# FFN-up with unsplit f32 weights, an explicit prologue order, and compressed entries kept in core order until they are turned

**Trace summary.** How to read it: one execution, slowest core, us unless ns; L and a number is a source line. 1 busy time by engine, 2 the same in 40 slices (tenths; PEclk the granted TensorE clock), 3 DMA queues, 4 the chain that set the end, 5 groups by cost and what they waited for, 6 DMA issues and landing times.

```text
span 358.5 us, 6863 instructions; the slowest of 8 cores (355.5 to 358.5 us)
## 1 busy us (share of the span) xinstructions
PE 303.5 (85%) x2110; PEld 238.9 (67%) x2110; DVE 262.8 (73%) x889; ACT 232.6 (65%) x618; POOL 215.1 (60%) x279
## 2 busy tenths in 40 slices
PE   7424693697699999799999999989898999989984
PEld 7302471255488778586778787868777788868863
DVE  2678417668979998897696867888878879774451
ACT  1342114659588868695887767868796778875550
POOL 2383427988988877879466546676665445631230
PEclk9656597889999999999999999999999999999999
DMA  6992000911220020013000100030000000000000
GB/s 187 304 341 95 0 0 6 331 76 33 85 60 0 3 61 0 2 58 122 0 2 0 61 0 3 29 91 1 2 2 2 0 2 3 1 2 15 3 15 29
DMA packets 6291, 18.15 MB, mean 51 GB/s; under 512 B 592, under 2 KB 2640, under 8 KB 5744
## 3 DMA queue, kind: packets, MB, share of 16 engines
q1 hardware_dynamic: 6256, 17.73, 15.5%
HBM read 17.20 MB, written 0.52 MB: 49 GB/s over the span
## 4 chain that ended last, share of the span: by engine, by line
PE 54%; DVE 24%; ACT 10%; issue 7%; DMA 3%; POOL 1%; SPq 0%; DVEq 0%; ACTq 0%; POOLq 0%
PE proj L1074 14%; PE context L1156 11%; PE proj L1253 8%; PE score L1074 5%; PE turn L1141 5%; PE proj L1243 4%; DVE prob L855 4%; PE turn L1186 3%; DMA wst<-wqkv 3%; DVE wof L895 2%; PE proj L1111 2%; DVE ss L800 2%; DVE y L795 2%; DVE ctx_f L822 2%; ACT pt L670 2%
## 5 line engine op out<-in xcount | busy, mean ns | idle before, releaser
L469 POOL TENSOR_SCALAR prob<-prob,rden 128x256 f32<-128x256 f32 x64 | 31.0, 485 | 84.4 <-DVE rden L865 76.5
L670 ACT ACTIVATE pt<-turn 128x512 f32<-128x512 f32 (+1 forms) x64 | 34.5, 539 | 42.1 <-PE turn L1141 42.1
L444 POOL TENSOR_TENSOR rot<-y,tabc 128x512 f32<-128x512 f32 x36 | 46.1, 1279 | 21.4 <-DVE y L795 15.2
L855 DVE SCALAR_TENSOR_TENSOR prob<-marked,es 128x224 f32<-128x224 f32 (+3 forms) x64 | 46.7, 730 | 0.0
L1156 PE MATMUL context<-pt,cvf 128*128 128x128 f32 x192 | 33.1, 281 | 9.0 <-DVE ctx_f L822 5.1
L1156 PEld LDWEIGHTS context<-pt,cvf 128*128 128x128 f32 x192 | 28.8, 190 | 17.3 <-ACT pt L670 8.7
L1156 PE MATMUL context<-pt,vf 128*128 128x128 f32 x256 | 39.0, 275 | 0.0
L621 ACT ACTIVATE prob<-sloc,nm,rq 128x256 f32<-128x256 f32 x64 | 38.0, 594 | 0.0
L429 POOL TENSOR_TENSOR wcl<-wst,wch 128x512 f16<-128x512 f32 x24 | 28.3, 1184 | 11.7 <-ACT wch L560 11.7
L1141 PE MATMUL turn<-cs,prob 128*128 128x128 f32 x224 | 34.9, 273 | 0.0
L1156 PEld LDWEIGHTS context<-pt,vf 128*128 128x128 f32 x256 | 33.7, 192 | 0.0
(11 more groups left out here) (156 smaller groups left out, 875.6 us busy)
## 6 DMA issues: line engine op xcount, KB each, us to landing
wst<-wqkv SPq DMA_DIRECT2D x12, 512.0 KB, 6.0
qkb_in<-qkb SPq DMA_DIRECT2D x8, 256.0 KB, 2.6
wof<-wo SPq DMA_DIRECT2D x1, 2048.0 KB, 12.5
stage<-w1t SPq DMA_DIRECT2D x1, 1024.0 KB, 14.7
stage<-w3t SPq DMA_DIRECT2D x1, 1024.0 KB, 18.6
stage<-w2t SPq DMA_DIRECT2D x1, 1024.0 KB, 7.0
sml<-small SPq DMA_DIRECT2D x1, 840.5 KB, 12.8
w2f<-tables SPq DMA_DIRECT2D x1, 528.0 KB, 11.2
```

Source lines behind the costliest of these rows:

```text
L444: pool.tensor_tensor(to, of, over_heads(tabc[:, tab, :]), ALU.mult).then_inc(rot_parts, 1)
L469: pool.tensor_scalar(prob[:, h, C:W], prob[:, h, C:W], rden[:, h, 1:2], 1.0, ALU.mult, ALU.mult).then_inc(p_ready, 1)
L670: act.activation(pt[:, i, 0:cols], T[i][:, 0:cols], ACT.Copy).then_inc(pt_ready, 1)
L855: dve.scalar_tensor_tensor(prob[:, h, 0:ns], marked[:, i, 0:ns], 0.5 * PICKED, es[:, i, 0:ns], ALU.is_ge, ALU.mult, accum_out=den[:, i, 0: ...
```

**Timings so far.**

- device time, median of 3 runs: 361.28 us (360.98 to 361.84)
- the profiled execution's own time: 360.63 us
- its span, slowest core (all eight: 355.5 to 358.5): 358.5 us
- PE busy: 303.5 us, 85%
- DVE busy: 262.8 us, 73%
- ACT busy: 232.6 us, 65%
- POOL busy: 215.1 us, 60%
- DMA: 18.15 MB
- chain that ended last, by engine: PE 54%, DVE 24%, ACT 10%, issue 7%, DMA 3%

**Task.**

```python
xn = layernorm(x)                                  # x: (4, 1024, 256)
# attention, 16 heads of 128
q  = rope(rmsnorm(xn @ Wq + bq) * qn_w)
w  = softmax((xn @ Wcmp + bcmp).reshape(B, 256, 4))       # four rows to one entry
ent = einsum('bcr,bcrh->bch', w, xn.reshape(B, 256, 4, 256))
ck = rope(rmsnorm(ent @ Wk + bk) * kn_w);  cv = ent @ Wv + bv
top = top_k(causal(q @ ck.T), 8);  ctx_sparse = softmax(top) @ cv[chosen]
lk = rope(rmsnorm(xn @ Wlk + blk) * kn_w); lv = xn @ Wlv + blv
ctx_local = softmax(window_128(q @ lk.T)) @ lv
s = (ctx_sparse + ctx_local) * 0.5 @ Wo + bo
# FFN
hidden = fwht(silu(xn @ W1.T) * (xn @ W3.T))              # 1024 wide
g = silu(hidden @ W2.T)
return x + s * g
```

**Change tried.** FFN-up multiplies W1 and W3 as loaded, in f32, with f32 query rows `xqf`; the f16 pairs of both weights and the instructions that made them are gone. Five of its sixteen jobs are in the prologue, eleven in steps 1 to 21; W2's load, its butterflies, Hadamard and FFN-down move to later steps, and `hid` holds both halves. Query rows come straight from TensorE, by a product with an identity or a zero matrix (`keep`, `next`). The compressed entries stay in the order in which the core holds its rows: each tile's product writes 32 columns of its own, and the order is put right when keys and values are turned, by a permutation (`natural`). The prologue is written out engine by engine, and the loads are reordered and cut.

```diff
-CS, CS_COLS = layout((("ident", P), ("column", C), ("had", P), ("mine", 2), ("entry", NT)))
+CS, CS_COLS = layout((("ident", P), ("keep", P), ("next", P), ("group", CT), ("had", P), ("natural", C // P * C)))
...
-VSTEP = (1, 2, 6, 10, 14)
+VSTEP = (2, 3, 6, 10, 14)
 SPLIT_HI = {(0, 0): -12, (0, 1): -11, (1, 0): -14, (1, 1): -13, (2, 0): -6, (2, 1): -5}
-START, LAST = -10, TILES + LAG_PV + 1
+START, LAST = -1, TILES + LAG_PV + 1
 PROJ, TURN, VAL, HAD, FFU, DOWN, WOUT = range(7)
 HALVES = 2
 HW = OWN // HALVES
 HT = HW // P
-STEPS = {HAD: (22, 23, 24, 25), DOWN: (28, 32, 59, 62),
-         FFU: (3, 6, 9, 12, 15, 18, 21, 24, 34, 37, 40, 43, 46, 49, 52, 55),
+FILL = 5
+STEPS = {HAD: (38, 39, 40, 41), DOWN: (50, 54, 57, 60),
+         FFU: (START,) * FILL + (1, 3, 5, 7, 9, 11, 13, 15, 17, 19, 21),
          WOUT: tuple(QT * q + 10 for q in range(QUADS - 1)) + (LAST - 1,)}
-BUTTERFLY_STEPS = (5, 8, 11, 14, 17, 19)
+BUTTERFLY_STEPS = (25, 27, 29, 31, 33, 35)
 BASE_STEPS = (56, 57, 61, 64)
-PREP_STEPS = ((-8, -7, -6, -5), (-4, -3, -2, -1))
 WARM = 22
@@ -123,8 +123,9 @@
     jobs = {m: [] for m in range(START, LAST)}
     for n, (_, _, _, ready) in enumerate(CHAIN):
-        jobs[ready].append((TURN, n))
-        jobs[ready - AHEAD["project"]].append((PROJ, n))
+        for kind, m in ((TURN, ready), (PROJ, ready - AHEAD["project"])):
+            if m >= 0:
+                jobs[m].append((kind, n))
     for g in range(NG):
         for j in range(KT):
...
+    jobs[START] = [(PROJ, 0), (PROJ, 1), (FFU, 0), (FFU, 1), (FFU, 2), (TURN, 0), (TURN, 1), (PROJ, 2), (FFU, 3),
+                   (FFU, 4), (TURN, 2), (PROJ, 3), (PROJ, 4), (PROJ, 5)]
     return jobs
...
-        w1h, w1l = sb("w1h", [P, KC, FF], F16), sb("w1l", [P, KC, FF], F16)
-        w3h, w3l = sb("w3h", [P, KC, FF], F16), sb("w3l", [P, KC, FF], F16)
         w2f = sb("w2f", [P, FC, HID], F32)
         wof = sb("wof", [P, NH, HID], F32)
         stg = [sb("stage0", [P, KC * FF], F32), sb("stage1", [P, KC * FF], F32)]
+        w1f, w3f = (stg[n][:, :].rearrange("p (k f) -> p k f", k=KC) for n in range(2))
         xio = stg[0][:, 0:QT * HID].rearrange("p (t h) -> p t h", t=QT)
         f_z = stg[0][:, QT * HID:2 * QT * HID].rearrange("p (t h) -> p t h", t=QT)
...
-        SCH = KC * FF // W
-        PREP = {m: n * SCH + i for n, steps in enumerate(PREP_STEPS) for i, m in enumerate(steps)}
-        def staged_parts(n):
-            _, h, l, buf = STAGED[n // SCH]
-            cols = slice(n % SCH * W, (n % SCH + 1) * W)
-            flat = "p a b -> p (a b)"
-            return h[:, :, :].rearrange(flat)[:, cols], l[:, :, :].rearrange(flat)[:, cols], \
-                stg[buf][:, n % SCH * W:(n % SCH + 1) * W]
+        ROWS = ((KS0, NT), (0, KS0))
+        GROUPS = ((3, 4, 5, 6, 7), (0, 1, 2))
+        QUERY_BANK = (T[1], X)
+        def key_rows_bank(n):
+            return (T[0][:, 0:KC * P].rearrange("p (k r) -> p k r", k=KC), slice(0, KC), slice(W, KVR)) if n == KC else \
+                (SC[n][:, :], n, slice(0, W))
...
-            load_weights(0, 1)
+            sp.dma_start(sml[:, 0:late], small[:, 0:late]).then_inc(small_in, 16)
+            load_bias(0, 1)
             sp.dma_start(scrap("tables"), tables).then_inc(tables_in, 16)
-            sp.dma_start(sml[:, :], small).then_inc(small_in, 16)
-            load_bias(0, 1)
+            for n, src in enumerate((w1t, w3t)):
+                sp.dma_start(stg[n][:, :], src).then_inc(stage_in[n], 16)
+            sp.dma_start(c_spread, spread).then_inc(spread_in, 16)
+            load_weights(0, 0)
             load_bias(0, 0)
-            load_weights(0, 0)
-            sp.dma_start(c_spread, spread).then_inc(spread_in, 16)
-            load_staged(0)
+            sp.dma_start(sml[:, late:SM_COLS], small[:, late:SM_COLS]).then_inc(late_in, 16)
+            sp.dma_start(cs[:, had:CS_COLS], consts[:, had:CS_COLS]).then_inc(late_in, 16)
             sp.dma_start(mask_words[:, :], masks).then_inc(masks_in, 16)
             load_weights(0, 2)
-            load_staged(1)
             load_weights(1, 1)
...
+                    sp.wait_ge(proj_done, PLACE[FFU, HALVES * FC - 1] + 1)
+                    sp.dma_start(stg[0][:, :], w2t).then_inc(w2_in, 16)
                 if g + 1 < NG:
                     load_weights(g + 1, 0)
                     load_weights(g + 1, 2)
...
             rope_tables(TAB_K, 0, KT + ET, "kw", "kws", tabk_ready)
+            rotate(0)
+            rotate(1)
+            k_scale(0)
+            k_scale(1)
             for k in range(KC):
                 weights_low(0, 0, k)
             rope_tables(TAB_Q, TAB_Q, QT, "qw", "qws", tabq_ready)
-            for m in range(START, LAST):
+            rotate(2)
+            rotate(3)
+            k_scale(3)
+            rotate(4)
+            for k in range(KC):
+                weights_low(0, 2, k)
+            for m in range(LAST):
                 if 0 <= m - LAG_SCALE < TILES:
                     scale(m - LAG_SCALE)
...
-                g, k = divmod(n, KC)
+                of, k, cols = key_rows_bank(n)
                 act.wait_ge(xt_done, n + 1)
-                cols = slice(0, W) if g == 0 else slice(W, KVR)
-                act.activation(xnh[:, k, cols], (SC, T)[g][k][:, 0:cols.stop - cols.start],
-                               ACT.Copy).then_inc(xth_done, 1)
-            def query_rows():
-                act.wait_ge(xtl_done, 2 * KC)
-                act.wait_ge(consts_in, 16)
-                for to, of in ((xqh, xnh), (xql, xnl)):
-                    act.activation(to[:, :, :], of[:, :, 0:OWN], ACT.Copy, scale=cst("mine")[:, 0:1]).then_inc(xq_part, 1)
+                act.activation(xnh[:, k, cols], of, ACT.Copy).then_inc(xth_done, 1)
+            def queries_high(k):
+                act.wait_ge(xqt_done, k + 1)
+                act.activation(xqh[:, k, :], QUERY_BANK[k][:, :], ACT.Copy).then_inc(xqh_done, 1)
+            def queries_full(k):
+                act.wait_ge(xqt_done, k + 1)
+                act.activation(xqf[:, k, :], QUERY_BANK[k][:, :], ACT.Copy).then_inc(xqf_done, 1)
...
             norm_factors(0)
             for k in range(KC):
                 weights_high(0, 1, k)
-            rows_high(0)
-            rows_high(1)
+            for n in range(KC + 1):
+                rows_high(n)
             norm_factors(1)
-            norm_factors(2)
...
             plain_columns(TAB_K, KT + ET, "kw", tabk_ready)
             for k in range(KC):
+                queries_high(k)
+                queries_full(k)
+            squares(0)
+            squares(1)
+            factors(0)
+            block_exp()
+            for k in range(KC):
                 weights_high(0, 0, k)
-            query_rows()
+            hidden_gate(0)
+            factors(1)
             plain_columns(TAB_Q, QT, "qw", tabq_ready)
+            hidden_gate(1)
+            hidden_gate(2)
+            act.wait_ge(late_in, 32)
             act.activation(bvh[:, :], par("bvt"), ACT.Copy, scale=0.5).then_inc(bv_done, 1)
-            for m in range(START, LAST):
+            copy_entries()
+            high(0)
+            high(1)
+            squares(2)
+            compressed_squares()
+            hidden_gate(3)
+            compressed_norms()
+            factors(2)
+            q_negate(2)
+            hidden_gate(4)
+            compressed_high()
+            compressed_values()
+            high(2)
+            squares(3)
+            for k in range(KC):
+                weights_high(0, 2, k)
+            factors(3)
+            squares(4)
+            for m in range(LAST):
                 if 0 <= m - LAG_SCALE < TILES:
                     scale(m - LAG_SCALE)
                 if 0 <= m - LAG_EXP < TILES:
                     exps(m - LAG_EXP)
-                if m == -9:
-                    block_exp()
                 for n in units_at("factor", m):
                     factors(n)
                 for (a, k), at in SPLIT_HI.items():
...
-                dve.tensor_tensor(xnl[:, k, cols], (SC, T)[g][k][:, 0:cols.stop - cols.start], xnh[:, k, cols],
-                                  ALU.subtract).then_inc(xtl_done, 1)
-            def row_logits():
+                dve.tensor_tensor(xnl[:, k, cols], of, xnh[:, k, cols], ALU.subtract).then_inc(xtl_done, 1)
+            def queries_low(k):
+                dve.wait_ge(xqf_done, k + 1)
+                dve.tensor_tensor(xql[:, k, :], QUERY_BANK[k][:, :], xqh[:, k, :], ALU.subtract).then_inc(xql_done, 1)
+            def row_logits(first, last):
                 dve.wait_ge(small_in, 16)
-                dve.wait_ge(xn_rows, NT)
-                for t in range(NT):
-                    if t >= 2:
-                        dve.wait_ge(lg_done, t - 1)
-                    dve.tensor_tensor_reduce(c_dot[:, t % 2, :], xrow[:, t, :], par("wcmp"), 1.0, 0.0, ALU.mult, ALU.add,
+                dve.wait_ge(xn_rows, last)
+                for n in range(first, last):
```

(205 more changed lines are left out.)

92 lines of the change are left out of this document (28 added, 64 removed).

**Estimate beforehand.** The prediction took a serial chain ahead of the loop to set the time there, and TensorE to be full in the loop with VectorE nearly so. Its sum was 361.3 - 13 - 3 - 2 + 1 = 344 us, range 335 to 353 us.

**After the run.** The edit saved 4.9% of the run time.

| | before | after |
|---|---|---|
| device time, median | 361.53 us (4 runs, 360.98 to 361.84) | 343.76 us (4 runs, 343.5 to 344.54) |
| ratio after to before | | 0.9514, 95% interval 0.9493 to 0.9534 |
| span of the profiled execution, slowest core | 358.5 us | 342.8 us |
| spans of all cores | 355.5 to 358.5 us | 337.6 to 342.8 us |

The account below looks back on a forecast made before the run.

Parts of the forecast that it names:

- net 13 us ahead of the loop: Ahead of the loop: step 0 about 13 us sooner, after charging 2 us for the up jobs in the prologue.
- The entry chain: Serial chain before step 0: 5 us saved on the block-diagonal matrices and 6 to 8 us on the entry products.
- The up jobs in the prologue: Prologue: five up jobs, some 9 us of TensorE at full clock, where it mostly waits; charged 2 us.
- The rest of the change ahead of the loop: First steps: query-row selection leaves VectorE and ScalarE, sixteen casts and subtractions of W1 and W3 vanish; helps, no figure.
- 3 us more from a smoother run into the steady rate: From step 0 into the steady loop: 3 us gained beyond the 13 us by which step 0 comes sooner.
- The loop: Full TensorE: sixteen old up jobs, 21 us, become eleven new ones, 19 us, 2 us less; 1 us given back for VectorE.
- 1 us for VectorE as the limit: In the loop: VectorE nearly full at 19.06 of 20 us, up jobs every second step; 1 us given back.
- last three terms: Smoother run into the steady rate 3 us, TensorE in the loop 2 us, less 1 us given back for VectorE.
- The way to be slower: Logit chain waits behind prologue up jobs at low clock and W1/W3 loads; VectorE limits 20 steps: about 365 us, slower 0.05.

**Why the prediction was right, and where it was not.**

The forecast was 344 us (335 to 353) with a chance of 0.93 of faster; the kernel takes 343.8 us. The sum was right; of its parts some missed, in opposite directions, and that they cancelled was luck. The net 13 us ahead of the loop were 12.8 us, but its parts were not those that had been added up.

**The entry chain.** The prediction put 11 to 13 us on it: 5 us on the block-diagonal matrices and 6 to 8 us on the products. In the chain of waits the products fell from 10.14 to 3.49 us, and the matrices from 5.31 us to one instruction of 0.42 us. With both put back into the changed kernel it took 354.8 us, 11.0 us more, and 3.1 us of that are the clock: the wide products ran at a granted clock of 0.71 (1 is 2.4 GHz, 0.5 is 1.2 GHz, a value between is a mean) and took 10.06 us, where 6.93 us is what they take at 1. In the kernel before, though, narrow entries alone brought 3.1 us (357.7 us), and in the changed kernel with no up job in the prologue about 7 us. So the size was right for the kernel that was measured, and not for the edit by itself. The prediction took it for granted that what a chain loses at its start arrives at its end, and its sum didn't ask at what clock the rest of the chain would run.

**The up jobs in the prologue.** This step failed. The prediction charged 2 us for them, as work put into stretches where TensorE mostly waits. With the narrow entries they shorten the prologue: with all sixteen in the loop the first tile of the loop, tile 0, started 1.6 us later. (With wide entries they lengthen it: there tile 0 started 3.9 us later with them than without.) TensorE was granted 0.79 and 0.78 from 20 to 60 us rather than 0.99 and 0.93, which means that it stood at 1.2 GHz for part of that time and not at 2.4, and the entries took 7.03 us in place of 3.49 us. With idle products in place of the jobs the clock was 0.97 and 0.94, the entries took 3.49 us, and the kernel gained 4 to 5 us (355.6 to 350.8 us). The remaining 7.0 us to 343.8 us are 9.9 us that the loop gains, less 2.8 us by which tile 0 comes later, with the jobs and the gates of their results (the instructions of ScalarE and VectorE behind them). The five jobs are 8.7 us of TensorE. But the runs without them in the prologue also had the butterflies and the Hadamard products in later steps, and over half of their loss in the loop arose around those, so this term isn't split further. The whole worth of the placement is 12 us, as much as the entries.

**The rest of the change ahead of the loop.** The prediction named the query rows and the casts as a help but gave them no figure; 13 us net left 2 to 4 us for them. With wide entries and no up job in the prologue, tile 0 still started 5.8 us sooner than in the kernel before. With narrow entries it started another 5.4 us sooner, and with the five jobs in the prologue another 1.6 us: in this order the three are the 12.8 us. So the unpriced term was too small, and the charge for the up jobs had the wrong sign once the entries were narrow.

**"3 us more from a smoother run into the steady rate".** This didn't happen: tile 0 is 12.8 us ahead of the kernel before, tile 20 is 11.8 us ahead and tile 28 is 13.0 us ahead. What did happen is that steps 1 to 24 hold eleven jobs of 1.74 us where eight of 1.32 us were (19.1 and 10.6 us of TensorE), and lost nothing by it in the end. From 80 to 100 us TensorE was busy for 14.95 of 20 us before and for 19.54 us after: it filled idle time of its own.

**The loop.** The prediction took 2 us off for TensorE and gave 1 us back for VectorE. Its prices were exact: an f32 up job takes 1.74 us (1.76 forecast), an f16 one 1.32 us (1.32 forecast). The up jobs as such are dearer in f32: with f16 products and no cast the median core is 3.2 us shorter (336.8 against 340.0 us). The loop gained 3.9 us, nearly all of it in the second half, where eight up jobs used to stand. The 1 us for VectorE as the limit isn't borne out: it fell from 19.06 to 15.89 us in the window from 100 to 120 us. GpSimd fell from 17.92 to 13.64 us there, as the butterflies had moved out, and VectorE, as I read it, waits for it less (that wasn't tried by itself). So the sum of the last three terms, 3 + 2 - 1 = 4 us, comes out at the measured 3.9 us by luck, with its parts exchanged.

**The way to be slower** was that the fixed order makes the chain wait behind up jobs at a low clock. The jobs do stand in the chain (1.92, 1.92 and 1.74 us), but the clock was high because of them. No load of W1 or W3 stands in the chain of waits.

The main cause of the measured 17.8 us is thus a pair: a shorter chain for the compressed entries (11.0 us when undone), and five up jobs taken out of the loop and put where TensorE waited (12 us when undone, with the Hadamard products later by it). With both undone the kernel takes 362.7 us, 1.7 us more than the kernel before: the explicit order, the dropped casts and the query rows from TensorE start the first tile 5.8 us sooner, and the loop gives 6.9 us back. Up jobs in f32 are dearer by 16 x 0.42 = 6.7 us of TensorE, but f16 products gave the changed kernel's loop only 2.5 us back where their price made it 4.6 us, so how much of the 6.9 us is theirs isn't shown. Nor is the rest of the change worth nothing: narrow entries bring 3.1 us in the kernel before and 7 us in the new order. The two parts overlap in the clock, and the 4.5 us that they do more together than apart are of the size of the 4 to 5 us of the idle products; that the clock is all of it isn't shown. What stays open is what the clock alone costs in the kernel before: idle products there ended later than the waits that they were to fill (362.5 us).

A smaller part, ahead of the loop, is contention. The same four VectorE products and additions in the chain of the compressed keys took 3.8 us of the chain of waits before and 1.3 us after. The last two of them, in the timeline of the kernel before (start and length in us):

```profile
57.57 1.16 POOL L429 TENSOR_TENSOR wcl<-wst,wch 128x512 f16<-128x512 f32 x1
...
59.19 1.15 POOL L484 TENSOR_TENSOR w1l<-stage,w1h 128x512 f16<-128x512 f32 x1 [0.47 <-ACT w1h L675]
59.25 1.25 DVE L960 TENSOR_TENSOR w2f<-w2f 128x128 f32<-128x128 f32 x1
60.30 1.31 POOL L444 TENSOR_TENSOR rot<-y,tabc 128x512 f32<-128x512 f32 x1
60.60 1.30 DVE L963 TENSOR_TENSOR w2f<-w2f 128x256 f32<-128x256 f32 x1
```

Timeline of the changed kernel, where GpSimd has nothing to do at that time:

```profile
50.12 0.29 DVE L975 TENSOR_TENSOR w2f<-w2f 128x128 f32<-128x128 f32 x1
50.51 0.43 DVE L978 TENSOR_TENSOR w2f<-w2f 128x256 f32<-128x256 f32 x1
```

1.25 and 1.30 us against 0.29 and 0.43 us, for the same shapes: a VectorE instruction that starts just behind one of GpSimd ends just behind it, 0.16 us and 0.29 us here. The Trainium skill's page "SBUF — State Buffer", section "Who interferes with whom", says that a VectorE instruction with two inputs in SBUF contends with a GpSimd instruction that reads SBUF, and calls the port pair that they share an exclusive lock. The traces agree: the 1.25 us end at 60.50 us, and GpSimd's 1.15 us at 60.34 us. The casts of W1 and W3 are not the only partner: with them left out of the kernel before, and the narrow entries in, the same two additions still took 0.77 and 1.19 us beside GpSimd's rotation and its casts of other weights. The 1.9 us that this run gained are thus not the price of this wait, which no run took by itself.

**What to carry to other kernels.**

Ahead of a full loop, look for stretches in which TensorE waits on a chain of other engines, and move real TensorE work there: it can pay twice, once because the loop no longer has it and once because the clock stays up for the chain's own products. Where the chain's own products were long it delayed the start of the loop by 3.9 us, and still gained 7.5 us in all. Read the granted clock beside each term of a chain before adding terms up, since the same 32 records took 3.49 us or 7.03 us here, and expect two cuts in one chain not to add. Idle products are a fair substitute only where they end before the wait does.

**What the runs showed of the hardware.**

A narrow f32 product is bounded by something other than its columns: 32 records of 32 columns took 3.49 us, 0.109 us for each, which is what a record of 128 columns takes at 2.4 GHz (eight in 0.89 us). One of 256 columns took 0.22 us (eight in 1.74 us). So cutting 256 columns to 32 made the entries at full clock not eight times but twice as fast (6.93 to 3.49 us). The Trainium skill's page "TensorE: Matmul & The Clock Gate", section "Weight-path perf modes — Fast Weight Load (FWL) and DoubleRow", says that the faster weight load doesn't serve f32; the traces agree in that an f32 load of 128 x 128 shows 190 ns and an f16 one 98 ns. That the load is what bounds the narrow product wasn't tried.

TensorE can be busy for most of a window and still be granted less than full speed: 18.02 of 20 us at 0.78 on the slowest core of the run with f16 up jobs, against 18.91 of 20 us at 0.99 in the changed kernel. The busy time of TensorE holds modelled ends that overlap, and in these two windows it doesn't tell which clock was granted.
